# Writing quantised values as int8 from the instruction that scales them, in an attention and expert block on eight cores

## The diff under test

ScalarE writes q, k, the scores and the attention output to int8 tiles, without the large constant. VectorE turns q, k and the attention output into f16 with one copy and takes the maximum of a score group in one reduction over the int8 tile. ScalarE's shift reads the int8 scores and writes the f16 tile that it formerly changed in place. GpSimd gets a third pass over the values, which writes them as int8, and VectorE's remaining pass lifts them to bf16. The block output is written as int8 by the bias addition. The score tile's reuse waits for the shift and the maximum two groups back, and the shift for the last reader of its f16 tile.

```diff
-        qf = sb("qf", [128, COLS], f32)
-        qr = sb("qr", [128, COLS], f16)
+        qf = sb("qf", [128, COLS], i8)
-        half = sb("half", [128, UNITS, HALF], f16)
+        sint = [sb(f"sint{i}", [128, UNITS, UW], i8) for i in range(2)]
-        of = sb("of", [128, COLS], f32)
-        orr = sb("orr", [128, COLS], f16)
+        of = sb("of", [128, COLS], i8)
+        p8 = sb("p8", [128, 3, C], i8)
+        v8 = sb("v8", [PAIRS, 4, C], i8)
...
 # ScalarE, queries and keys: only the wait and the type of qf change
-                            sc.wait_ge(*a_qk_rnd.at(b, i - 1))
+                            sc.wait_ge(*a_qk.at(b, i - 1))
...
 # ScalarE, shift of the scores
+                            if part == 0:
+                                sc.wait_ge(*b_front.at(b, NF * (g - 2) + B_R))
+                            shifted, scores = ai[(g + b) % 2], sint[(g + b) % 2]
                             for i in range(part * n, part * n + n):
-                                last = S.activation(sc16[:, i, :], sc16[:, i, :], ACT.Relu, bias=nmax[:, i:i + 1])
+                                last = S.activation(shifted[:, i, :], scores[:, i, :], ACT.Relu, bias=nmax[:, i:i + 1])
...
 # ScalarE, scores out of PSUM
-                        yb = ai[(g + b) % 2]
+                        yb = sint[(g + b) % 2]
                         sc.wait_ge(*b_sc_ps.at(b, n))
                         if n % 8 == 0:
-                            sc.wait_ge(*b_front.at(b, NF * (g - 2) + B_R))
+                            sc.wait_ge(*b_sub.at(b, g - 2))
+                            sc.wait_ge(*b_front.at(b, NF * (g - 2) + B_MAX))
-                                         ACT.Identity, scale=cc(KAPPA), bias=hmagic[:]).then_inc(b_y.sem, 1)
+                                         ACT.Identity, scale=cc(KAPPA)).then_inc(b_y.sem, 1)
...
 # ScalarE, attention output
-                            S.activation(of[:], B_AV[:, 0:COLS], ACT.Identity, scale=cc(KO), bias=magic[:]
+                            S.activation(of[:], B_AV[:, 0:COLS], ACT.Identity, scale=cc(KO)
...
 # GpSimd, values
                         G.tensor_tensor(vf[:], vf[:], row(1), ALU.add).then_inc(a_v_lin.sem, 1)
+                        pool.wait_ge(*a_v_lin.at(k, 1))
+                        pool.wait_ge(*a_v_dve.at(k - 1))
+                        G.tensor_scalar(v8[:], vf[:], 1.0, 1.0, ALU.mult, ALU.mult).then_inc(a_v_lin.sem, 1)
...
 # VectorE
             def round_qk(b, par, i):
-                ts(qr[:], qf[:], MAGIC, MAGIC, ALU.add, ALU.subtract).then_inc(a_qk_rnd.sem, 1)
-                ve.wait_ge(*a_qk_rnd.at(b, i))
-                ts(dst, qr[:], 127.0, -128.0, ALU.min, ALU.max).then_inc(a_qk.sem, 1)
+                V.tensor_copy(dst, qf[:]).then_inc(a_qk.sem, 1)
             def values(b, par):
-                ts(vf[:], vf[:], MAGIC * VLIFT, MAGIC * VLIFT, ALU.add, ALU.subtract).then_inc(a_v_dve.sem, 1)
-                ts(vt[par][0:PAIRS, :, :, 0:DH], heads, 127.0 * VLIFT, -128.0 * VLIFT, ALU.min, ALU.max
-                   ).then_inc(a_v_dve.sem, 1)
+                ts(vt[par][0:PAIRS, :, :, 0:DH], heads, VLIFT, None, ALU.mult).then_inc(a_v_dve.sem, 1)
             def softmax_max(b, g):
-                ts(sc16[:], sc16[:], HMAGIC - 128.0, HMAGIC + 127.0, ALU.max, ALU.min).then_inc(sem, 1)
-                V.tensor_tensor(half[:], sc16[:, :, 0:HALF], sc16[:, :, UW - HALF:UW], ALU.max).then_inc(sem, 1)
-                V.tensor_reduce(rmax[:], half[:], AX.X, ALU.max).then_inc(sem, 1)
+                V.tensor_reduce(rmax[:], sint[(g + b) % 2][:], AX.X, ALU.max).then_inc(sem, 1)
             def attention_out(b, g):
-                ts(orr[:], of[:], MAGIC, -128.0, ALU.subtract, ALU.max).then_inc(v_rnd.sem, 1)
-                ts(oT[:, g, :], orr[:], 127.0, None, ALU.min).then_inc(v_o.sem, 1)
+                V.tensor_copy(oT[:, g, :], of[:]).then_inc(v_o.sem, 1)
             def c_residual(b):
-                V.tensor_tensor(pf[:], pf[:], prow[:, 1, :].unsqueeze(1).to_broadcast([128, 3, C]), ALU.add).then_inc(sem, 1)
+                V.tensor_tensor(p8[:], pf[:], prow[:, 1, :].unsqueeze(1).to_broadcast([128, 3, C]), ALU.add).then_inc(sem, 1)
-                ts(pf[:], pf[:], MAGIC, MAGIC, ALU.add, ALU.subtract).then_inc(sem, 1)
-                ts(pf[:], pf[:], 127.0, -128.0, ALU.min, ALU.max).then_inc(sem, 1)
-                V.scalar_tensor_tensor(h2[:], pf[:], s3, hres[:], ALU.mult, ALU.add).then_inc(sem, 1)
+                V.scalar_tensor_tensor(h2[:], p8[:], s3, hres[:], ALU.mult, ALU.add).then_inc(sem, 1)
```

More of the change, by code:

```diff
@@ L74, in build @@
     dt, ALU, ACT, AX = mybir.dt, mybir.AluOpType, mybir.ActivationFunctionType, mybir.AxisListType
-    f32, f16, bf16, u16, i16 = dt.float32, dt.float16, dt.bfloat16, dt.uint16, dt.int16
+    f32, f16, bf16, u16, i16, i8 = dt.float32, dt.float16, dt.bfloat16, dt.uint16, dt.int16, dt.int8
     ctx = ExitStack()
@@ L121, in build @@
         negh = sb("negh", [128, 6], f32)
-        magic = sb("magic", [128, 1], f32)
         lift = sb("lift", [128, 1], f32)
@@ L125, in build @@
         patlow = sb("patlow", [128, 1], f32)
-        hmagic = sb("hmagic", [128, 1], f32)
         x = sb("x", [128, 3, 2 * C], f32)
@@ L253, in build @@
         a_qk_lin = Signal("a_qk_lin", 6)
-        a_qk_rnd = Signal("a_qk_rnd", 6)
         a_qk = Signal("a_qk", 6)
@@ L257, in build @@
         a_v_act = Signal("a_v_act", 2)
-        a_v_lin = Signal("a_v_lin", 2)
-        a_v_dve = Signal("a_v_dve", 2)
+        a_v_lin = Signal("a_v_lin", 3)
+        a_v_dve = Signal("a_v_dve")
         b_sc_ps = Signal("b_sc_ps", 24)
         b_y = Signal("b_y", 24)
-        b_front = Signal("b_front", 3 * 8)
+        b_front = Signal("b_front", 3 * 6)
         b_back = Signal("b_back", 3 * 7)
@@ L275, in build @@
         v_lin = Signal("v_lin", 3)
-        v_rnd = Signal("v_rnd", 3)
         v_o = Signal("v_o", 3)
@@ L321, in build @@
         A_HD, A_H, A_STAT, A_AGG, A_VAR, A_XN = range(6)
-        B_CLIP, B_HALF, B_MAX, B_NEG, B_Q1, B_XQ, B_P2, B_R = range(8)
+        B_MAX, B_NEG, B_Q1, B_XQ, B_P2, B_R = range(6)
         B_E, B_SUM, B_S4, B_RS4, B_F4, B_T6, B_PAT = range(7)
-        NF, NB = 8, 7
-        (C_SCALE, C_BIAS, C_RND, C_CLIP, C_H2, C_STAT, C_AGG, C_VAR, C_T, C_HI, C_LO,
-         C_TOP, C_REP, C_MR, C_MASK, C_D, C_NUM, C_DEN, C_RCP, C_E1, C_E2, C_SUM, C_SR, C_W) = range(24)
+        NF, NB = 6, 7
+        (C_SCALE, C_BIAS, C_H2, C_STAT, C_AGG, C_VAR, C_T, C_HI, C_LO,
+         C_TOP, C_REP, C_MR, C_MASK, C_D, C_NUM, C_DEN, C_RCP, C_E1, C_E2, C_SUM, C_SR, C_W) = range(22)
         NC_ = 40
@@ L669, in body @@
                             pe.wait_ge(*v_lin.at(bv, g - 1))
-                            pe.wait_ge(*a_v_dve.at(bv, 1))
+                            pe.wait_ge(*a_v_dve.at(bv))
                         pe.wait_ge(*v_pt.at(bv, 4 * g + i))
@@ L748, in body @@
                                 if runs(k):
-                                    sc.wait_ge(*a_v_dve.at(k, 1))
+                                    sc.wait_ge(*a_v_lin.at(k, 2))
                             n = 2 - i
@@ L793, in body @@
                             sc.wait_ge(*b_front.at(b, NF * g + B_NEG))
-                            sc16 = ai[(g + b) % 2]
+                            if part == 0:
+                                sc.wait_ge(*b_front.at(b, NF * (g - 2) + B_R))
+                            shifted, scores = ai[(g + b) % 2], sint[(g + b) % 2]
                             for i in range(part * n, part * n + n):
-                                last = S.activation(sc16[:, i, :], sc16[:, i, :], ACT.Relu, bias=nmax[:, i:i + 1])
+                                last = S.activation(shifted[:, i, :], scores[:, i, :], ACT.Relu, bias=nmax[:, i:i + 1])
                             if part == len(SHIFT_STEPS) - 1:
@@ L818, in body @@
                         g, i = n // 8, (n % 8) // 2 * 3
-                        yb = ai[(g + b) % 2]
+                        yb = sint[(g + b) % 2]
                         sc.wait_ge(*b_sc_ps.at(b, n))
                         if n % 8 == 0:
-                            sc.wait_ge(*b_front.at(b, NF * (g - 2) + B_R))
+                            sc.wait_ge(*b_sub.at(b, g - 2))
+                            sc.wait_ge(*b_front.at(b, NF * (g - 2) + B_MAX))
                         if n % 2 == 0:
                             S.activation(yb[:, i:i + 2, :], B_SC[:, 0:2 * UW].rearrange("p (u n) -> p u n", u=2),
-                                         ACT.Identity, scale=cc(KAPPA), bias=hmagic[:]).then_inc(b_y.sem, 1)
+                                         ACT.Identity, scale=cc(KAPPA)).then_inc(b_y.sem, 1)
                         else:
-                            S.activation(yb[:, i + 2, :], score_bank(b, n)[:, 0:UW], ACT.Identity, scale=cc(KAPPA), bias=hmagic[:]
+                            S.activation(yb[:, i + 2, :], score_bank(b, n)[:, 0:UW], ACT.Identity, scale=cc(KAPPA)
                                          ).then_inc(b_y.sem, 1)
```

(45 more changed lines are left out.)

## What the kernel has to compute

```python
def fq_act(t, s):
    q = jnp.clip(jnp.round(t / s) + ZP, 0.0, 255.0)      # ZP = 128
    return (q - ZP) * s
h = x @ fq_weight(w_qkv, sw_qkv).T + b_qkv
h = fq_act(h, s_a1)                                       # q, k, v
q, k, v = ...
attn = jnp.einsum('bhnd,bhmd->bhnm', q, k) * Dh ** (-0.5)
attn = fq_act(attn, s_attn)                               # scores
attn = log_int_softmax(attn, s_attn)                      # powers of two from integers
o = jnp.einsum('bhnm,bhmd->bhnd', attn, v)
o = fq_act(o.transpose(0, 2, 1, 3).reshape(B, N, C), s_a2)
o = o @ fq_weight(w_proj, sw_proj).T + b_proj
return fq_act(o, s_a3)
...
h = pooled(x); h = h + attention(layernorm(h)); h = h + experts(layernorm(h))   # 16 experts, 4 per token
```

## Baseline

| | before |
|---|---|
| measured, median of 3 runs | 588.69 us (588.12 to 591.0) |
| profiled execution, span of its slowest core | 586.1 us (the 8 cores: 578.2 to 586.1) |
| TensorE, matmul | 426.3 us busy, 73% |
| VectorE | 446.5 us busy, 76% |
| ScalarE | 395.0 us busy, 67% |
| GpSimd | 180.7 us busy, 31% |
| chain that ended last | TensorE 35%, VectorE 33%, ScalarE 12%, issue 11%, DMA 5% |
| TensorE busy, 200 to 586 us | about 337 of 386 us |
| VectorE busy, 0 to 200 us | about 165 us of its 446.5 |

### Profiler output for the unedited kernel

The page is one execution under the profiler, slowest core; times in us unless marked ns, Lnnn a source line. Parts: engine busy times, 40 slices in busy tenths (PEclk is TensorE's granted clock), DMA queues, the critical chain, the costliest instruction groups (busy, mean ns, idle before and its releaser), DMA issues.

```text
span 586.1 us, 7825 instructions; the slowest of 8 cores (578.2 to 586.1 us)
## 1 busy us (share of the span) xinstructions
PE 426.3 (73%) x2460; PEld 282.1 (48%) x2460; DVE 446.5 (76%) x726; ACT 395.0 (67%) x764; POOL 180.7 (31%) x189
## 2 busy tenths in 40 slices
PE   1359144348331779999669799985979998789996
PEld 1124012124121447666446476653657775557775
DVE  6836998988998869989985979899868855743442
ACT  1058466678652789999749699984877875446662
POOL 1350892957566310305042003154020401300000
PEclk9999999999655699999879799997988999899998
DMA  6410631111300042111000512310054240047310
GB/s 157 111 43 2 201 107 54 55 54 55 93 1 0 0 114 66 54 43 41 13 1 20 124 55 54 55 43 0 1 106 85 62 82 14 1 108 117 74 50 20
DMA packets 24693, 34.22 MB, mean 58 GB/s; under 512 B 5770, under 2 KB 22090, under 8 KB 24522
## 3 DMA queue, kind: packets, MB, share of 16 engines
q1 hardware_dynamic: 23596, 33.46, 22.7%
q10 hardware_dynamic: 1056, 0.26, 0.2%
HBM read 32.42 MB, written 1.28 MB: 57 GB/s over the span
## 4 chain that ended last, share of the span: by engine, by line
PE 35%; DVE 33%; ACT 12%; issue 11%; DMA 5%; POOL 1%; SPq 0%; DVEq 0%; ACTq 0%; POOLq 0%
PE bank L614 17%; PE bank L643 10%; DVE q L1009 4%; DVE ee L1152 3%; DVE rsum L1160 3%; DVE pat L1178 3%; DMA lring<-w_rows 3%; DVE pf L1009 2%; DVE th L1009 2%; ACT ee L810 2%; DVE rmax L1126 2%; ACT ai L796 2%; PE bank L686 1%; DVE uring L1277 1%; ACT ai L824 1%
## 5 line engine op out<-in xcount | busy, mean ns | idle before, releaser
L643 PE MATMUL bank<-w,uring 128*128 128x192 f32 x576 | 114.9, 339 | 0.0
L643 PEld LDWEIGHTS bank<-w,uring 128*128 128x128 f32 x576 | 101.5, 199 | 7.6 <-issue 1.7
L614 PE MATMUL bank<-tT,w1h 128*128 128x384 f16 x384 | 98.5, 340 | 5.4 <-ACT lring L785 2.6
L926 POOL TENSOR_SCALAR ee<-ee,rs 128x187 f32<-128x187 f32 x96 | 55.5, 596 | 151.8 <-DVE rs L1164 151.7
L614 PE MATMUL bank<-tT,w1l 128*128 128x384 f16 x384 | 97.9, 338 | 0.0
L1281 DVE SCALAR_TENSOR_TENSOR uring<-lring,uring 128x384 f32<-128x384 f32 x96 | 55.0, 573 | 30.0 <-ACT lring L787 22.1
L785 ACT ACTIVATE lring<-bank,lift 128x384 f32<-128x384 f32 x96 | 55.5, 578 | 28.8 <-PE bank L614 21.6
L614 PE MATMUL bank<-tT,w1hR 128*128 128x384 f16 x192 | 65.0, 338 | 0.0
L704 ACT ACTIVATE uring<-bank 128x384 f32<-128x384 f32 x96 | 46.4, 483 | 24.6 <-PE bank L614 24.5
L787 ACT ACTIVATE lring<-lring,roof 128x384 f32<-128x384 f32 x96 | 59.1, 615 | 3.1
L796 ACT ACTIVATE ai<-ai,nmax 128x187 f16<-128x187 f16 x144 | 51.6, 440 | 10.7 <-DVE nmax L1009 10.7
(11 more groups left out here) (181 smaller groups left out, 811.1 us busy)
## 6 DMA issues: line engine op xcount, KB each, us to landing
lring<-w_rows SPq DMA_DIRECT2D x96, 96.0 KB, 4.1
wring<-w_rows SPq DMA_DIRECT2D x96, 96.0 KB, 3.6
lring<-in_w SPq DMA_DIRECT2D x4, 768.0 KB, 4.7
uring<-in_w SPq DMA_DIRECT2D x4, 768.0 KB, 4.7
w<-in_w SPq DMA_DIRECT2D x1, 2304.0 KB, 9.8
x<-in_x SPq DMA_DIRECT2D x8, 192.0 KB
ee<-in_wqk SPq DMA_DIRECT2D x1, 960.0 KB, 7.2
out<-res SPq DMA_DIRECT2D x8, 96.0 KB
```

What stands on the lines that cost most here:

```text
L614: last = mm(ps[:, 0:COLS], w[:, col:col + 128], T[:, j, :], start=n == 0, stop=n == 4)
L643: last = mm(o, slot_cols(u[t3 % RING][:, :], s), w2[:, t3, :], start=False, stop=t3 == TILES - 1, skip_group_check=True)
L926: last = G.tensor_scalar(ee[:, i, :], ee[:, i, :], rs4[:, i:i + 1], 1.0, ALU.mult, ALU.mult)
```

## On the chip

Change in run time: -3.1%.

The kernel after takes 572.22 us (median of 4 runs, 568.32 to 576.4) against 589.13 us before on the same chip: ratio 0.9693, 95% interval 0.9638 to 0.9748, that is 18 us less (the two medians themselves differ by 16.9). The profiled execution has a span of 566.5 us on its slowest core (559.1 to 566.5). TensorE is busy for 423.5 us, VectorE for 427.3, ScalarE for 384.8 and GpSimd for 181.6.

What follows compares the result with a forecast made beforehand. VectorE was taken as busiest where the change acts, with TensorE, ScalarE and VectorE full together in the experts; 8 us ahead plus about 7 behind, less 1.5 for GpSimd, gave 13.5: 588.7 to about 575 us, range 563 to 585.

Steps and rivals of the forecast that it cites:

- Scores: VectorE's clipping, halving and reducing, 2.93 us per group, become one 2489 ns reduction: 0.44 us saved, 12 times, 5.3 us.
- ScalarE was left out of the sum: ScalarE keeps its number of instructions, and int8 output was expected to cost it nothing; no saving counted.
- Queries and keys: On VectorE, 581 ns rounding and about 425 limiting become one 475 ns copy: 0.53 us saved, 24 times, 12.7 us.
- The attention output, the values and the block output: VectorE passes removed: attention output 311 ns, 12 times, 3.7 us; values 555 ns, 4 times, 2.2; block output 3.7.
- Where it returned: Before 200 us, 8 of about 10 us saved count; behind it about 7 of 17, since TensorE idles only about 49 us.
- The counted 27.5 us of VectorE: All VectorE savings on scores, queries, keys, attention output, values and block output together: about 27.5 of 446.5 us.
- GpSimd's added pass: One more GpSimd pass over the values, about 1.9 us, 4 times, ahead of its softmax scaling; charged 1 to 2 us.
- The opposite outcome that was named: Slow int8: reduction 3.5 us instead of 2.5, GpSimd's conversion 4 instead of 1.9, time about 593 us; slower had chance 0.07.

## Review

### Why the prediction was right in its time, and where its steps were wrong

The prediction was 575 us from 588.7, a gain of 13.5 us; 18 us (14.8 to 21.3) were measured. The main cause is of the kind it named, VectorE passes that went, but most of all those over the scores and not those over queries and keys: with the scores put back as before the kernel took 0.9847 of the time before instead of 0.9693, so half the gain hangs on them. By place the sum was near: what it expected ahead of the experts came, and behind them it was 3 us short. By part it was not, and one term was missing; that too much on the queries and keys and too little on the scores and on ScalarE met near the right time is luck.

- Scores: a single int8 reduction over 2244 elements was priced at 2489 ns and took 2477, so VectorE's saving, 5.3 us, was right (35.1 to 29.7 is 5.4). Its worth was not: the prediction let VectorE's time behind 200 us come back by two fifths. With the scores put back as three f16 passes, and ScalarE's evictions kept short, the kernel took 0.9799 of the time before, against 0.9693: 6 us for these passes. They are links between ScalarE's evictions and ScalarE's shift, and VectorE's tile work for the experts queues behind them: ScalarE's two waits for VectorE from the experts' start on fell from 10.0 us to 6.4 (median core). Putting a bias tile back on both sides makes the difference 3.5 us (0.9847 against 0.9788, with intervals that overlap). Two more readings narrow this. The mean span of all eight cores over a kernel's runs varies less than the slowest core: it is 572.3 us with three passes and the bias tile and 567.4 with one reduction and a bias tile, 4.9 us (standard error about 1). And from the first expert tile to the end the median core takes 373.8 against 368.4 us with bias tiles, 374.1 against 368.9 without. So it is about 5 us, nearly all of it behind the experts' start. It is more than the passes' own lengths over the 7 groups there, which fell from 19.9 to 17.4 us, and what else of the new score tile has part in it was not isolated.
- ScalarE was left out of the sum: "I expect int8 output to cost it nothing" was right for int8, but the scores and the attention output also lost the bias tile, 91 to 93 ns on each of 108 evictions, 10 us of ScalarE. With a tile of zeros given back the kernel took 0.9788 of the time before instead of 0.9693 (5.6 us); left out of the scores of a kernel with three passes, the bias tile was worth 0.5%, and left out of the kernel before 0.3%. None of the three differences is clear of its intervals by itself. By the mean span of all cores they are 2.6 us (567.4 against 564.8), 2.7 and 1.9 us (standard errors 0.5 to 1.2, the last two against each kernel's own time before), so the missing term was 2 to 3 us. The traces show it ahead of the experts: the tile of zeros put the first expert tile 1.6 us later, and the stretch behind it was no longer. The Trainium skill says in "ScalarE: Activation LUTs", section "What ACT_TABLE_LOAD costs", that each operand of one value per partition read through a pointer adds about 93 ns to an ACTIVATE; the traces agree, 558 against 652 ns.
- Queries and keys were the largest term, 12.7 us of VectorE's. It lost 10.4, and alone they brought 2 us (ratio 0.9965, up to 0.9999). Ahead of the experts VectorE waited 15.3 us for ScalarE's q and k evictions before and with the shorter passes alike: a shorter pass behind such a wait can leave the end of the next wait where it was. But what they are worth depends on what else is gone. With the passes over the values and the two outputs already shortened, shortening those over q and k brought the first expert tile 3.6 us earlier (174.3 to 170.7 us from VectorE's last pass over their weights), and alone 0.7. The step that failed is the one that counted each pass there as worth its length because the engine was nearly full: that held for all of them together, and not for one part by itself.
- The attention output, the values and the block output: priced at 9.6 us of VectorE and found at 11.5, since the values' second pass also shrank, from 1034 to 547 ns, when it read int8. Alone they brought 6 us (0.9897). Four of the passes that they had stood in the chain ahead of the first expert tile, with 3.3 us together, and that tile came 2.2 us earlier; the other 4 us are not located.
- Where it returned: 8 us were expected ahead of the experts and 7 behind. The median core shows 7.3 and 10.0. The first came about as it was counted: up to the first expert tile VectorE's busy time fell by 8.0 us (median core, 160.7 to 152.7), its idle time hardly changed (36.2 and 37.1), and the tile came 7.3 us earlier. The second was held down by a step that failed: it sized what could return behind the experts by TensorE's idle time, 49 of 386 us, as if its busy time were fixed. Of the 10.0 us, some 5.3 are idle time of TensorE and 4.7 its busy time, which for the same 2092 matmuls fell from 340.1 to 335.4 us (median core). TensorE's granted clock, as a mean over that stretch, was 0.93 to 0.94 on the eight cores before and 0.95 to 0.96 after; summed over pieces of 4 us, the median core spent 49 of 379 us at the lower level (1.2 GHz) before and 34 of 369 after. The rows show TensorE idling before the clock fell. First the whole stretch in the kernel before and then in the kernel after, each on its slowest core, then 25 us of the kernel before (length, busy time and instructions of TensorE, weight load, VectorE, ScalarE and GpSimd, granted clock, DMA share, GB/s):

```profile
196.10:581.00 384.90, 340.46 (x2092) 238.49 (x2090) 284.35 (x492) 286.10 (x558) 68.98 (x85) 0.94 0.23 53
```

```profile
191.00:561.70 370.70, 336.96 (x2092) 236.58 (x2090) 273.30 (x452) 281.33 (x557) 67.62 (x87) 0.95 0.19 55
```

```profile
320.00:325.00 5.00, 5.00 (x34) 3.50 (x32) 1.77 (x5) 3.98 (x8) 1.37 (x4) 1.00 0.61 109
325.00:330.00 5.00, 1.82 (x11) 0.92 (x10) 4.79 (x9) 2.63 (x7) 0.00 (x0) 1.00 0.57 140
330.00:335.00 5.00, 5.00 (x18) 3.45 (x19) 4.83 (x6) 4.59 (x12) 0.00 (x0) 0.56 0.29 92
335.00:340.00 5.00, 5.00 (x25) 3.09 (x24) 4.69 (x9) 2.74 (x5) 0.00 (x0) 0.76 0.28 89
340.00:345.00 5.00, 5.00 (x33) 3.64 (x31) 4.62 (x8) 4.48 (x9) 0.00 (x0) 1.00 0.20 67
```

TensorE works for 1.82 of 5 us while VectorE is busy for 4.79, and then gets through 18 matmuls in 5 us at a granted clock of 0.56, where it did 34 at 1.00. The chain of waits of the kernel before shows what TensorE waits for there, VectorE's block sum (res), which in VectorE's order stands behind the three passes over a score group (start us, us, what):

```profile
324.88 0.67 DVE ai L1009
...
325.56 0.77 DVE half L1124
...
326.36 1.34 DVE rmax L1126
...
328.99 0.55 DVE res L1289
329.54 0.28 DVE res L1290
...
329.86 1.63 PE bank L637 x6
```

So a VectorE pass behind the experts' start can cost TensorE the wait for it and then more time at the lower clock. How much of the 4.7 us each removed pass brought was not isolated.

- The counted 27.5 us of VectorE became 19.2. Passes that the change doesn't touch became longer ahead of the experts: five f16 additions went from 1626 to 1852 ns there, five tiny passes that negate the maximum from 244 to 552 (means). The groups of VectorE in the kernel after, from 20 to 192 us and then from 200 to 500 us, show what this depends on:

```profile
L1149 DVE TENSOR_REDUCE rsum<-ee 128x12 f32<-128x2244 f32 x4 | 10.0, 2491 | 0.1
L1133 DVE TENSOR_TENSOR xq<-ai,xq 128x2244 f16<-128x2244 f16 x5 | 9.3, 1852 | 0.2
L1009 DVE TENSOR_SCALAR q<-q 128x2244 int16<-128x2244 f16 x5 | 7.1, 1423 | 0.2
...
L1098 DVE CAST qT<-qf 128x384 f16<-128x384 int8 x7 | 6.0, 852 | 8.8 <-ACT qf L735 8.8
```

```profile
L1149 DVE TENSOR_REDUCE rsum<-ee 128x12 f32<-128x2244 f32 x7 | 17.4, 2489 | 0.2
...
L1133 DVE TENSOR_TENSOR xq<-ai,xq 128x2244 f16<-128x2244 f16 x7 | 9.3, 1329 | 0.2
...
L1009 DVE TENSOR_SCALAR q<-q 128x2244 int16<-128x2244 f16 x7 | 5.2, 746 | 0.2
...
L1098 DVE CAST qT<-qf 128x384 f16<-128x384 int8 x5 | 1.8, 362 | 0.1
```

The reduction takes the same time in both stretches; the f16 passes and the int8 copy take 1.4 to 2.4 times as long in the first, where GpSimd prepares the expert weights (114 us busy in the first 196, against 68 in the next 304). That GpSimd causes it was not tried by a run of its own. The Trainium skill's "GPSIMD Engine Reference", section "1. Specifications", says that GpSimd shares its SBUF interface with VectorE and contends with VectorE's instructions in a two-port mode or with two SBUF inputs; the three softmax passes that read two tiles took 1.04 to 1.4 times as long in the first stretch, which fits that, unevenly, and in which mode the other passes run the rows do not show.

- GpSimd's added pass was charged 1 to 2 us; it took 829 ns, and VectorE's wait for GpSimd's softmax scaling went from 1.2 to 1.5 us in all, so nothing was lost there.

The opposite outcome that was named, int8 being slow, did not come: the int8 reduction costs what the f32 one does, and GpSimd's conversion 0.8 us, not 4.

In one line: of 18 us, about 9 hang on the scores, passes and bias tile together, and about 9 on the rest, of which the values and the two outputs brought 6 alone and the queries and keys 2 alone.

### What to carry to other kernels

Price a removed pass by the wait at its other end, not by its length: 10.4 us of q and k passes behind ScalarE's evictions gave 2 us alone, and 5.4 us of score passes between two ScalarE steps gave about 5. Try parts together as well as singly: ahead of the experts two parts brought 5.9 us together, and 0.7 and 2.2 alone. When an instruction writes its result in the quantised type, look at the operands that go as well as at the passes: here a constant's tile was worth some 92 ns on each eviction. Do not take an engine's idle time for all that can be won on it, when its granted clock falls behind its gaps. And take a pass's price from the stretch in which it runs, since the same copy took 362 or 852 ns.

### What the runs showed of the hardware

- An ACTIVATE from PSUM took 89 to 94 ns less without a bias tile, at 374, 187 and 384 elements alike, and within 2 ns the same whether it wrote f32, f16 or int8.
- VectorE's maximum over 2244 int8 values took 2477 ns, and its sum over as many f32 values 2489: the smaller type made the reduction no faster.
- GpSimd's scaling pass from f32 to int8 over 94 x 768 took 829 ns, while its two passes with a second tensor over the same shape took 2002 and 1806.
- Behind a gap in which TensorE worked for 1.82 of 5 us, its granted clock was 0.56 over the next 5 us, and 18 matmuls took the time of 34.
